# Weights' maxima over the partitions by a matmul with ones instead of GpSimd, in a fused cross-attention and low-rank expert kernel

## The chip, the cores and the metric

The kernel runs on one core of one Trainium2 chip. The metric is the device time of one launch in microseconds. Three runs of the kernel before gave 1652.97, 1649.21 and 1651.11 us; the median is 1651.11 us. The profile is of one further execution, of 1647.67 us, of which the span from the first to the last instruction is 1645.9 us.

## The reference, cut to what matters

There are 32 sequences of 128 tokens with 1024 features, each with a context of its own of the same shape. A layer norm is followed by grouped-query cross-attention (32 query heads, 8 key and value heads, 32 features each), a residual, a second layer norm, a router that takes 16 of 64 experts of rank 8, and a second residual.

```python
x = x + xattn(_layernorm(x), ctx, ctx, Wq, bq, Wk, bk, Wv, bv, Wo, bo)
x = x + ffn(_layernorm(x), A_w, B_w, Wq_w, keys)
# xattn: Q = query @ Wq + bq; K, V = key @ Wk + bk, value @ Wv + bv
#        w = softmax(Q K^T / sqrt(32)); y = w V; return y @ Wo + bo
# ffn:   scores = (x @ Wq_w.T) @ keys.T                  # 64 experts
#        gate = softmax over the 16 largest scores, scattered back to 64
#        z = (x @ A_w.T).reshape(.., 64, 8) * gate[.., None]
#        return z.reshape(.., 512) @ B_w.T * 2.0
```

## The kernel before, in words

A tile is one sequence, 128 tokens on the 128 partitions. The 32 tiles pass through a software pipeline of five stages: `n` (layer norm and split of x and the context), `a` (queries, keys, values), `b` (scores, softmax, probabilities times values), `c` (output projection and first residual), `d` (second layer norm, router, experts, second residual). Iteration i works on stage a of tile i, b of tile i-1, c of tile i-2 and d of tile i-3, and prepares tile i+1. Iterations -1, 0, 1 and 2 are written out straight, 3 to 29 are a hardware loop (`STEADY`, L50), 30 to 34 are straight again. Each engine has a program of its own that runs strictly in order; semaphores tie the five together.

Every matmul is done in two halves: a tensor is split into a high float16 part and a float16 remainder, and three products (high by high, high by low, low by high) are added in PSUM. A weight is scaled by a power of two before it is split. For that the kernel needs the weight's largest absolute value over all 128 partitions:

- `weight_max` (VectorE, L691) takes the maximum of a pair of 128x512 blocks on each partition, into a column of `amax`.
- `weight_max_all` (GpSimd, L1303) spreads the maximum over the partitions with one `partition_all_reduce` into `amax_all`.
- `weight_scale` (VectorE, L696) reduces `amax_all` to one column, `peak`, and makes from it the power of two and its inverse, `undo` and `apply`: four small operations.
- `weight_high` (ScalarE, L1098) writes the high part of a block, and for the expert weights A and B also the scaled block; the low part is made by VectorE (`weight_low`, L710) for Wq and Wo and by GpSimd (L1308) for A and B. The parts overwrite the raw weight a few blocks behind.

Five weights go through this: Wq (`WQ`) at the end of iteration -1, the router (`WR`, folded with the expert keys by TensorE in `fold_router`, L632) from the end of iteration 0, Wo (`WO`) in iterations 0 to 2, A (`WA`) and B (`WB`) in iterations 1 and 2. `split_jobs` (L264) says which blocks are handled beside which of the eight head slots of an iteration. `peak` and what follows sits in `scale_job` and `router_weight` of VectorE.

A head slot g of stage b works on one key and value head: TensorE makes four score blocks (L611), VectorE takes their maxima and turns them into the exponential's bias (`head_max`, L800 to L813), ScalarE takes four exponentials (L1162) and copies the high part (L1150), GpSimd subtracts for the low part (L1349), a DMA transpose from SyncE's queue brings the probabilities to `pt` (L404), TensorE multiplies them with the values two slots later (L627 to L629), VectorE divides (`head_out`, L815). `head_max` of slot 0 needs `exp_scale`, which GpSimd makes at the head of an iteration (`tile_scales`, L1325, L1337).

TensorE walks 56 steps an iteration (`iteration`, L665): scores every seventh, and in between the steps of the linear layers, Q0 and Q1 (steps 0 to 15), A (16 to 23, stage d), keys and values (24 to 31), B (32 to 39, stage d), output (40 to 55), with turns (transposes) at given steps; `X0` at step 8 turns the second layer norm's result. At the end of iteration 2 it waits for the last low blocks of the router, A and B (L680 to L683), before iteration 3, the first with a stage d.

SyncE's queue issues the loads, the transposes and `stack_queries` (L406), which copies the query parts to `qt` in three slots of four small DMAs for each half of the heads.

Of the kernel before, what the change touches and what calls it, by code (L numbers as in the profile page):

```python
# [29 lines left out]
P = 128  # L30
# [19 lines left out]
STEADY = (3, TILES - 2)  # L50
# [61 lines left out]
def xattn_ffn_kernel(nc, x, ctx_t, wq, bq, wkv, bkv, wo, bo, a, b, wr, keys_t, out):  # L112
    with ExitStack() as stack:
# [31 lines left out]
        amax, amax_all = ({n: sb(f"{name}{n}", [P, PAIRS[n] + (n == WQ)]) for n in PAIRS} for name in ("amax", "amax_all"))  # L145
# [59 lines left out]
        def bank(name):  # L205
# [15 lines left out]
        w_max_all, w_peak, w_low, w_undo, w_apply = ({n: sem(f"w_{name}{n}") for n in PAIRS} for name in (  # L221
            "max_all", "peak", "low", "undo", "apply"))
# [41 lines left out]
        def split_jobs(i, g):  # L264

            first = ([("max", WO, 4), ("max", WO, 5), ("max", WO, 6), ("max", WO, 7)],
                     [("scale", WO), ("split", WO, 0, 1)],  # L270
                     [("split", WO, 2, 3)],
                     [("split", WO, 4, 5)],
                     [("split", WO, 6, 7), ("max", WA, 0)],
                     [("split", WO, 8, 9), ("max", WA, 1)],
                     [("split", WO, 10, 11), ("max", WA, 2)],
                     [("split", WO, 12, 13), ("max", WA, 3)])
            second = ([("scale", WA), ("split", WO, 14, 15), ("max", WB, 0)],
                      [("split", WA, 0, 1), ("max", WB, 1)],
                      [("split", WA, 2, 3), ("max", WB, 2)],
                      [("split", WA, 4, 5), ("max", WB, 3)],  # L280
                      [("split", WA, 6, 7)],
                      [("scale", WB), ("split", WB, 0, 2)],
                      [("split", WB, 3, 5)],
                      [("split", WB, 6, 7)])
# [77 lines left out]
        def _(sp):  # L362
# [60 lines left out]
            def iteration(i):  # L423
# [43 lines left out]
                if "a" in on:  # L467
                    stack_queries(i, on, 0, 1)
                turn_probs(on, 4)
                if "a" in on:  # L470
                    stack_queries(i, on, 0, 2)
# [20 lines left out]
        def _(pe):  # L492
# [42 lines left out]
            def linear_step(i, on, step):  # L535
# [21 lines left out]
                if unit == 4 and "d" in on:  # L557
                    if k % ZT == 0:
                        pe.wait_ge(*turned(i, "z"))
                    project(i, f"B{k // ZT}", zt_h, zt_l, high[WB], low[WB], k % ZT, ZT - 1, k)  # L560
# [7 lines left out]
            def turn_step(i, on, name):  # L568
# [15 lines left out]
                elif name == "k":  # L584
                    pe.wait_ge(k_hi, on["a"] + 1)
                    pe.wait_ge(k_lo, on["a"] + 1)
                    turn_stack(i, name, k_stack, 0)
                elif name == "S":
                    pe.wait_ge(*turned(i, "X0"))
# [42 lines left out]
            def fold_router():  # L632

                pe.wait_ge(w_loaded[WR, 0], 16)
                pe.wait_ge(keys_loaded, 16)
                for h in range(2):
# [8 lines left out]
                m.then_inc(fold_ready, 1)  # L645

# [18 lines left out]
            def iteration(i):  # L665
# [4 lines left out]
                for step in range(STEPS):  # L670
# [4 lines left out]
                    if step % SLOT == 4:  # L675
                        times_values(on, step // SLOT)
                    linear_step(i, on, step)
                if at(i, 0):
# [10 lines left out]
        def _(dve):  # L689
# [5 lines left out]

            def weight_scale(n):  # L696

                one = slice(n, n + 1)
                dve.wait_ge(w_max_all[n], 1)
                dve.tensor_reduce(peak[:, one], amax_all[n][:, :], AX_X, ALU.max).then_inc(w_peak[n], 1)  # L700
# [17 lines left out]
            def fold_router():  # L718
# [7 lines left out]
                weight_max(WR, 0, wr_keys)  # L726

            def router_weight():
                weight_scale(WR)
# [4 lines left out]
            def query_weight():  # L734
# [5 lines left out]
                for j in range(PAIRS[WQ]):  # L740
                    pair_max(WQ, j)
                weight_scale(WQ)
# [260 lines left out]
            def iteration(i):  # L1003
# [8 lines left out]
                head_max(on, 0)  # L1012
                scale_job(i, 0)
# [7 lines left out]
                weight_job(i, 0)  # L1021
                head_max(on, 1)
# [30 lines left out]
                head_out(i, on, 3)  # L1053
                weight_job(i, 3)
                if d:
                    turn_low(i, "z", zt_h[:, :, :], zt_l[:, :, :])
# [17 lines left out]
                if at(i, 0):  # L1074
                    pair_max(WO, 2)
                    pair_max(WO, 3)
# [20 lines left out]
        def _(act):  # L1097
# [88 lines left out]
            def out_high(i, on):  # L1186
# [5 lines left out]
                if not at(i, 2):  # L1192
                    act.wait_ge(ot_turned, 32 * on["c"])
                act.wait_ge(o_done, 8 * on["c"] + 8)
# [15 lines left out]
            def iteration(i):  # L1210
# [27 lines left out]
                if d:  # L1238
                    turn_high(i, "X0", x1t_h[:, 0:4, :])
# [49 lines left out]
        def _(pool):  # L1289
# [61 lines left out]
            def iteration(i):  # L1351
# [6 lines left out]
                if at(i, 1):  # L1358
                    weight_max_all(WO)
                if at(i, 2):  # L1360
                    weight_low(WA, 0, 1)
# [8 lines left out]
                for g in range(1, 3):  # L1370
                    probs_low(on, g)
                if n:
                    pool.wait_ge(xn_hi, on["n"] + 1)
                    pool.tensor_tensor(xn_l, x_in[:, :], xn_h, ALU.subtract).then_inc(xn_lo, 1)
                if at(i, 2):
                    weight_low(WA, 2, 3)
                probs_low(on, 3)
                if at(i, 2):
                    weight_low(WA, 4, 5)
                    weight_max_all(WB)  # L1380
                probs_low(on, 4)
                if at(i, 2):
                    weight_low(WA, 6, 7)
                probs_low(on, 5)
                if at(i, 2):
                    weight_low(WB, 0, 2)
# [3 lines left out]
                if at(i, 2):  # L1390
                    weight_low(WB, 3, 5)
                probs_low(on, 6)
                if at(i, 2):
                    weight_low(WB, 6, 6)
                probs_low(on, 7)
                if at(i, 2):
                    weight_low(WB, 7, 7)
                if in_tail(i) and c:
                    norm_rstd(1, on["c"])
                if at(i, 0):  # L1400
                    weight_max_all(WR)
                if at(i, 1):
                    weight_max_all(WA)
                if at(i, FIRST):
                    weight_max_all(WQ)
# [29 lines left out]
```

## Time and profile before

| | before |
|---|---|
| runs, us | 1649.21, 1651.11, 1652.97 |
| profiled execution, us | 1647.67 |
| its span, us | 1645.9 |
| TensorE matmul busy | 1474.1 us, 90% |
| VectorE, ScalarE, GpSimd busy | 70%, 51%, 36% |
| mean granted TensorE clock | 0.962 of full speed |

The span falls in three parts. Up to 70 us the weights come in, iteration -1 prepares Wq and iteration 0 makes the first queries, keys and values. From 70 to 214.5 us run the iterations 1 and 2, in which stages b and c join and Wo, the router, A and B are prepared. From 214.5 us on an iteration of full work takes about 46 us, and the last 100 us empty the pipeline. A profile's row gives the start, the duration, the engine, the line, the operation with output and input, the count, and in brackets the idle time of the engine ahead of it with what ended it; "issue" is a wait that nothing in the trace explains.

### The profile page before, as it was taken

How to read it: one execution, taken by the hardware profiler on the slowest of the kernel's cores; microseconds unless marked ns; L12 is line 12 of the kernel's file. 1: busy time of each engine (PE TensorE's matmuls, PEld its weight loads, DVE VectorE, ACT ScalarE, POOL GpSimd, SP SyncE). 2: the span in 40 equal slices, each digit the busy share in tenths (PEclk: the TensorE clock that was granted, in tenths of full speed). 3: DMA queues.
4: the chain of work that ended last, by engine and by line, in shares of the span. 5: the costliest groups of instructions: out<-in, count | busy, mean ns of one | idle time of the engine just before them, and what ended most of it. 6: DMA issues, size and time to landing. Idle time of an engine off the chain costs nothing.

```text
span 1645.9 us, 44311 instructions
## 1 busy us (share of the span) xinstructions
PE 1474.1 (90%) x15800; PEld 1033.3 (63%) x15800; DVE 1160.1 (70%) x2424; ACT 845.1 (51%) x1736; POOL 599.0 (36%) x548
## 2 busy tenths in 40 slices
PE   2734589999999999999999999999999999999877
PEld 2624366676666677676666777667666667766533
DVE  6465457777777777777777777777777787777553
ACT  4154655555555555555555555555555555555430
POOL 2222643334333334434333333433433343443220
PEclk9767799999999999999999999999999999999899
DMA  9432455556555555555655555555655555555340
GB/s 362 138 75 57 81 105 126 137 128 147 136 125 124 130 134 123 133 130 137 143 127 129 134 126 136 118 135 126 146 137 131 123 137 129 130 123 116 91 94 26
DMA packets 463364, 209.25 MB, mean 127 GB/s; under 512 B 420283, under 2 KB 444987, under 8 KB 461660
## 3 DMA queue, kind: packets, MB, share of 16 engines
q1 hardware_dynamic: 463324, 208.72, 53.5%
q8 instruction: 24, 0.39, 0.1%
q14 instruction: 16, 0.13, 0.0%
HBM read 66.01 MB, written 16.78 MB: 50 GB/s over the span
## 4 chain that ended last, share of the span: by engine, by line
issue 25%; PE 24%; DVE 17%; POOL 10%; ACT 10%; DMA 7%; SPq 4%; POOLq 1%; ACTq 0%; DVEq 0%
PE lin L516 16%; DMA pt<-wkv_raw 6%; ACT wkv_raw L1162 6%; POOL wkv_raw L1349 4%; SPq L447 4%; POOL ctx_l L1389 4%; PE lin L531 4%; DVE score_max L807 3%; DVE exp_bias L812 3%; DVE b_space L835 2%; PE turn L498 2%; DVE k_stack L859 2%; ACT wkv_raw L1150 2%; DVE kv L852 1%; DVE kv_max L854 1%
## 5 line engine op out<-in xcount | busy, mean ns | idle before, releaser
L1162 ACT ACTIVATE wkv_raw<-scores,exp_bias,exp_scale 128x128 f32<-128x128 f32 x1024 | 384.7, 457 | 439.7 <-DVE exp_bias L812 438.9
L1349 POOL TENSOR_TENSOR wkv_raw<-wkv_raw 128x512 f16<-128x512 f32 x256 | 298.1, 1165 | 703.3 <-ACT wkv_raw L1150 696.3
L531 PE MATMUL lin<-xt_h,wq_space 128*128 128x128 f16 x4096 | 381.5, 221 | 0.9 <-DVE wq_space L712 0.9
L531 PE MATMUL lin<-xt_l,wq_space 128*128 128x128 f16 x2048 | 367.9, 221 | 0.0
L516 PE MATMUL lin<-wo_space,wkv_raw 128*128 128x512 f16 x1536 | 365.5, 381 | 1.3 <-DMA wkv_raw<-b_space 1.3
L531 PEld LDWEIGHTS lin<-xt_h,wq_space 128*128 128x128 f16 x4096 | 320.4, 99 | 1.8 <-DVE wq_space L712 1.2
L812 DVE TENSOR_SCALAR exp_bias<-score_max,exp_scale 128x4 f32<-128x4 f32 x256 | 203.7, 796 | 46.9 <-POOL exp_scale L1337 18.6
L516 PEld LDWEIGHTS lin<-wo_space,wkv_raw 128*128 128x128 f16 x1536 | 142.0, 98 | 148.3 <-issue 3.7
L531 PEld LDWEIGHTS lin<-xt_l,wq_space 128*128 128x128 f16 x2048 | 203.0, 99 | 0.0
L516 PE MATMUL lin<-b_space 128*128 128x512 f16 x768 | 187.9, 385 | 1.4 <-DVE b_space L797 1.4
L807 DVE TENSOR_REDUCE score_max<-scores 128x4 f32<-128x512 f32 x256 | 174.8, 683 | 18.2 <-PE scores L611 15.1
L516 PE MATMUL lin<-a_space 128*128 128x512 f16 x768 | 183.5, 382 | 3.3 <-DVE a_space L797 2.6
L627 PE MATMUL pv<-v_parts,pt 128*128 128x33 f16 x1024 | 105.3, 179 | 89.4 <-DMA pt<-wkv_raw 57.6
L1150 ACT ACTIVATE wkv_raw<-wkv_raw 128x512 f16<-128x512 f32 x256 | 161.3, 630 | 24.1 <-DMA pt<-wkv_raw 0.5
L627 PEld LDWEIGHTS pv<-v_parts,pt 128*128 128x128 f16 x1024 | 86.5, 96 | 128.4 <-DMA pt<-wkv_raw 72.9
L516 PE MATMUL lin<-wkv_h,ctx_h 128*128 128x512 f32 x256 | 117.3, 458 | 3.3 <-issue 3.3
L516 PEld LDWEIGHTS lin<-a_space 128*128 128x128 f16 x768 | 70.3, 98 | 74.0 <-issue 3.6
L516 PEld LDWEIGHTS lin<-b_space 128*128 128x128 f16 x768 | 70.2, 98 | 71.8 <-issue 5.9
L611 PE MATMUL scores<-wkv_raw,qt 96*128 96x128 f16 x1024 | 102.1, 223 | 10.7 <-POOL b_space L1312 7.2
L611 PEld LDWEIGHTS scores<-wkv_raw,qt 96*128 96x128 f16 x1024 | 74.9, 99 | 57.1 <-issue 17.7
L822 DVE RECIPROCAL inv_sum<-pv 128x4 f32<-128x4 f32 x256 | 44.6, 174 | 91.0 <-PE pv L629 90.4
L516 PE MATMUL lin<-wkv_l,ctx_h 128*128 128x512 f32 x256 | 104.1, 407 | 0.0
(134 smaller groups left out, 2458.4 us busy)
## 6 DMA issues: line engine op xcount, KB each, us to landing
x_in<-x SPq DMA_DIRECT2D x32, 512.0 KB, 3.8
ctx_raw<-ctx_t SPq DMA_DIRECT2D x32, 512.0 KB, 3.9
qt<-qf_h SPq DMA_DIRECT2D x512, 32.0 KB, 1.9
wq_space<-x SPq DMA_DIRECT2D x31, 512.0 KB, 3.5
out<-wo_space SPq DMA_DIRECT2D x31, 512.0 KB, 2.9
qt<-qf_l SPq DMA_DIRECT2D x256, 32.0 KB, 2.4
wq_space<-wq SPq DMA_DIRECT2D x4, 1024.0 KB, 10.1
wo_space<-wo SPq DMA_DIRECT2D x4, 1024.0 KB, 9.5
```

The lines of the kernel that those rows point to most:

```text
L447: sp.dma_start_transpose(dst[:, :, :], src).then_inc(ot_turned, 16)
L516: m = pe.matmul(lin[b][:, :], lhs[:, k, :], rhs[:, block, :], start=(k == 0 and n == 0), stop=(k == last and n == 2))
L531: m = pe.matmul(dst, w[:, KT * h + n, e * P:(e + 1) * P], t[:, n, :], start=False, stop=(n == KT - 1 and p == 2))
L611: m = pe.matmul(scores[g % 2][:, j * P:(j + 1) * P], qt[:, j, g, :], kt[:, g, :], start=True, stop=True)
L627: pe.matmul(dst[:, 0:DH + 1], pt[:, par, j, :], v_parts[:, head, 0:DH + 1], start=True, stop=False)
L807: dve.tensor_reduce(score_max[:, par, :], heads, AX_X, ALU.max).then_inc(s_maxed, 1)
L812: dve.tensor_scalar(exp_bias[:, par, :], score_max[:, par, :], exp_scale[:, 0:1], -1.0, ALU.mult, ALU.mult).then_inc(s_biased, 1)
L822: dve.reciprocal(inv_sum[:, par, :], pv_heads[:, :, DH]).then_inc(sum_inverted, 1)
L1150: act.activation(p_h[par], probs[:, par, :], ACT.Copy).then_inc(p_hi, 1)
L1162: e = act.activation(probs[:, g % 2, head], scores[g % 2][:, head], ACT.Exp, bias=exp_bias[:, g % 2, j:j + 1], scale=exp_scale[:, 0:1])
L1349: pool.tensor_tensor(p_l[par], probs[:, par, :], p_h[par], ALU.subtract).then_inc(p_lo, 1)
L1389: pool.tensor_tensor(ctx_l[:, :, :], ctx_raw[:, :, :], ctx_h[:, :, :].bitcast(F32), ALU.subtract).then_inc(ctx_split, 1)
```

## The change

1. The GpSimd all-reduce is gone. A new `weight_spread` on VectorE reduces `amax` to one column `top` and multiplies it with the identity, which gives a 128x128 bfloat16 matrix with the partitions' maxima on its diagonal. TensorE multiplies it with a matrix of ones (`weight_peak`), so that each partition of `lin[2]` holds all 128 maxima, and `weight_scale` reduces these 128 columns instead of `amax_all`.
2. The five weights pass through one PSUM bank in a fixed order (WQ, WR, WO, WA, WB); TensorE does the five matmuls at given places: WQ at the end of iteration -1, WR and WO ahead of steps 1 and 8 of iteration 1, WA ahead of its step 29, WB ahead of step 8 of iteration 2.
3. `split_jobs` is shifted: all of Wo's maxima are taken in iteration 0 (six in its slot 6), A's in slots 0, 2 and 3 of iteration 1, B's in its slots 4 to 7; A's split begins in slot 0 of iteration 2, B's scale is taken in slot 3 instead of 5, and B's split begins in slot 4.
4. Iteration 3 leaves the loop and is written out. The wait for the router, A and B at the end of iteration 2 becomes waits at their use in iteration 3: the router ahead of turn `S`, A and B block by block ahead of each step; ScalarE gets two waits before it overwrites the spare rooms of A and B.
5. In iteration 0 the second and third slot of `stack_queries` for the first half follow the first at once, ahead of the transposes of the next tile.

```diff
-STEADY = (3, TILES - 2)
+STEADY = (4, TILES - 2)
...
-            first = ([("max", WO, 4), ("max", WO, 5), ("max", WO, 6), ("max", WO, 7)],
+            first = ([("max", WA, 0), ("max", WA, 1)],
                      [("scale", WO), ("split", WO, 0, 1)],
-                     [("split", WO, 2, 3)],
-                     [("split", WO, 4, 5)],
-                     [("split", WO, 6, 7), ("max", WA, 0)],
...
+                     [("split", WO, 2, 3), ("max", WA, 2)],
+                     [("split", WO, 4, 5), ("max", WA, 3)],
+                     [("split", WO, 6, 7), ("max", WB, 0)],
...
-            second = ([("scale", WA), ("split", WO, 14, 15), ("max", WB, 0)],
-                      [("split", WA, 0, 1), ("max", WB, 1)],
...
-                      [("scale", WB), ("split", WB, 0, 2)],
-                      [("split", WB, 3, 5)],
+            second = ([("scale", WA), ("split", WO, 14, 15), ("split", WA, 0, 0)],
+                      [("split", WA, 1, 2)],
+                      [("split", WA, 3, 4)],
+                      [("scale", WB), ("split", WA, 5, 6)],
+                      [("split", WA, 7, 7), ("split", WB, 0, 0)],
+                      [("split", WB, 1, 3)],
+                      [("split", WB, 4, 5)],
                       [("split", WB, 6, 7)])
...
# TensorE
+            PEAK_AT = {(1, 1): WR, (1, 8): WO, (1, 29): WA, (2, 8): WB}
+            def weight_peak(n):
+                at_n = PEAKS.index(n)
+                if n == WR:
+                    pe.wait_ge(fold_kept, 1)
+                if at_n:
+                    pe.wait_ge(w_peak[PEAKS[at_n - 1]], 1)
+                pe.wait_ge(w_spreaded, at_n + 1)
+                pe.matmul(lin[2][:, 0:P], ones16[:, :], w_spread[:, :], start=True, stop=True).then_inc(w_max_all, 1)
...
-                if at(i, 2):
-                    pe.wait_ge(w_lo[WR], 1)
-                    pe.wait_ge(w_lo[WA], BLOCKS[WA])
-                    pe.wait_ge(w_lo[WB], BLOCKS[WB])
+                    if at(i, 3):
+                        pe.wait_ge(w_peak[WB], 1)
+                        pe.wait_ge(w_lo[WA], k + 1)
...
# VectorE
+            def weight_spread(n):
+                one = slice(n, n + 1)
+                at_n = PEAKS.index(n)
+                dve.wait_ge(w_max[n], PAIRS[n] + (n == WQ))
+                dve.tensor_reduce(top[:, one], amax[n][:, :], AX_X, ALU.max).then_inc(w_top, 1)
...
+                dve.tensor_tensor(w_spread[:, :], ident16[:, :], top[:, one].broadcast_to([P, P]), ALU.mult).then_inc(w_spreaded, 1)
...
-                dve.tensor_reduce(peak[:, one], amax_all[n][:, :], AX_X, ALU.max).then_inc(w_peak[n], 1)
+                dve.tensor_reduce(peak[:, one], lin[2][:, 0:P], AX_X, ALU.max).then_inc(w_peak[n], 1)
...
# GpSimd
-            def weight_max_all(n):
-                pool.wait_ge(w_max[n], PAIRS[n] + (n == WQ))
-                pool.partition_all_reduce(amax_all[n][:, :], amax[n][:, :], P, bass.bass_isa.ReduceOp.absmax).then_inc(w_max_all[n], 1)
...
# SyncE, iteration 0
+                if at(i, 0):
+                    stack_queries(i, on, 0, 1)
+                    stack_queries(i, on, 0, 2)
```

## Rows read from the trace of the kernel before

**Rows 1.** Page, chain that ended last: shares of the span by engine.

```profile
issue 25%; PE 24%; DVE 17%; POOL 10%; ACT 10%; DMA 7%; SPq 4%; POOLq 1%; ACTq 0%; DVEq 0%
```

**Rows 2.** By stretch: length; PE, PEld, DVE, ACT, POOL busy (count); clock; DMA share, GB/s.

```profile
70.00:214.50 144.50, 70.33 (x746) 55.01 (x744) 72.94 (x143) 75.03 (x144) 54.04 (x51) 0.71 0.32 67
308.50:354.40 45.90, 45.02 (x500) 31.74 (x498) 35.27 (x75) 24.85 (x52) 17.86 (x17) 1.00 0.57 129
1500.00:1546.00 46.00, 45.51 (x499) 31.91 (x498) 28.75 (x69) 23.39 (x51) 13.37 (x14) 1.00 0.45 101
```

**Rows 3.** Timeline of GpSimd (POOL): all-reduces and the operations that follow them.

```profile
79.10 0.18 POOL L1337 TENSOR_TENSOR exp_scale<-kv_undo,exp_const 128x1 f32<-128x1 f32 x1 [7.18 <-issue]
...
89.15 0.39 POOL L1306 PARTITION_ALL_REDUCE amax_all<-amax  x1 [6.02 <-issue]
97.05 0.59 POOL L1323 TENSOR_TENSOR rstd<-var_eps,minus_half 128x1 f32<-128x1 f32 x1 [7.51 <-issue]
...
184.96 0.40 POOL L1306 PARTITION_ALL_REDUCE amax_all<-amax  x1 [6.30 <-issue]
```

**Rows 4.** Chain of waits, start of the span: start, duration, what.

```profile
19.41 2.79 issue
```

**Rows 5.** Timeline of ScalarE: exponentials of six head slots, iterations 1 to 3.

```profile
79.72 1.51 ACT L1162 ACTIVATE wkv_raw<-scores,exp_bias,exp_scale 128x128 f32<-128x128 f32 x4 [17.68 <-DVE exp_bias L812]
...
132.13 1.51 ACT L1162 ACTIVATE wkv_raw<-scores,exp_bias,exp_scale 128x128 f32<-128x128 f32 x4 [2.47 <-DVE exp_bias L812]
...
150.09 1.51 ACT L1162 ACTIVATE wkv_raw<-scores,exp_bias,exp_scale 128x128 f32<-128x128 f32 x4 [14.51 <-DVE exp_bias L812]
...
184.27 1.50 ACT L1162 ACTIVATE wkv_raw<-scores,exp_bias,exp_scale 128x128 f32<-128x128 f32 x4 [0.81 <-DVE exp_bias L812]
...
200.15 1.48 ACT L1162 ACTIVATE wkv_raw<-scores,exp_bias,exp_scale 128x128 f32<-128x128 f32 x4
...
216.25 1.51 ACT L1162 ACTIVATE wkv_raw<-scores,exp_bias,exp_scale 128x128 f32<-128x128 f32 x4 [4.61 <-DVE exp_bias L812]
```

**Rows 6.** Timeline of VectorE (DVE), iterations 1 and 2: waits and Wo's maxima.

```profile
79.37 0.23 DVE L812 TENSOR_SCALAR exp_bias<-score_max,exp_scale 128x4 f32<-128x4 f32 x1 [7.41 <-POOL exp_scale L1337]
79.51 4.59 DVE L693 TENSOR_REDUCE amax<-wo_space 128x1 f32<-128x1024 f32 x4
...
89.57 0.16 DVE L700 TENSOR_REDUCE peak<-amax_all 128x1 f32<-128x8 f32 x1 [4.54 <-POOL amax_all L1306]
...
97.67 1.65 DVE L790 TENSOR_SCALAR x_in<-x_in,mean_var,rstd 128x1024 f32<-128x1024 f32 x1 [2.98 <-POOL rstd L1323]
...
149.75 0.23 DVE L812 TENSOR_SCALAR exp_bias<-score_max,exp_scale 128x4 f32<-128x4 f32 x1 [11.22 <-POOL exp_scale L1337]
```

**Rows 7.** Timeline, iteration 0: the keys' maxima, spread and multiplied with ones.

```profile
56.56 0.42 DVE L859 TENSOR_TENSOR k_stack<-ident,kv_max 128x256 bf16<-128x256 f16 x1
57.13 0.27 PE L582 MATMUL turn<-k_stack,ones 128*128 128x256 bf16 x1 [2.15 <-DVE k_stack L859]
57.44 0.42 DVE L867 TENSOR_REDUCE kv_max_all<-turn 128x2 f32<-128x256 f32 x1 [0.45 <-PE turn L582]
```

**Rows 8.** Page, costliest groups: first matmul of the keys' and values' steps.

```profile
L516 PE MATMUL lin<-wkv_h,ctx_h 128*128 128x512 f32 x256 | 117.3, 458 | 3.3 <-issue 3.3
```

**Rows 9.** Timeline of SyncE's queue, iteration 0: query stacking and the next transposes.

```profile
40.19 2.93 SPq L420 DMA_DIRECT2D qt<-qf_h  x4
50.82 1.25 SPq L462 DMA_TRANSPOSE xt_h<-xn  x1
```

**Rows 10.** Timeline of ScalarE, iteration 2: first operation of B's split, context copy.

```profile
188.12 0.70 ACT L1103 ACTIVATE b_space<-b_space,apply 128x512 f16<-128x512 f32 x1
...
199.20 1.04 ACT L1274 ACTIVATE ctx_h<-ctx_raw 128x1024 fp32r<-128x1024 f32 x1
```

**Rows 11.** Timeline of TensorE (PE): first scores of iteration 3.

```profile
214.51 0.61 PE L611 MATMUL scores<-wkv_raw,qt 96*128 96x128 f16 x4 [7.24 <-POOL b_space L1312]
```

**Rows 12.** Chain of waits, iteration 3: turn X0.

```profile
223.33 0.44 PE turn L498 x4
```

More of the change, by code:

```diff
@@ L144, in xattn_ffn_kernel @@
         PAIRS = {WQ: 8, WO: 8, WA: 4, WB: 4, WR: 1}
-        amax, amax_all = ({n: sb(f"{name}{n}", [P, PAIRS[n] + (n == WQ)]) for n in PAIRS} for name in ("amax", "amax_all"))
+        PEAKS = (WQ, WR, WO, WA, WB)
+        amax = {n: sb(f"amax{n}", [P, PAIRS[n] + (n == WQ)]) for n in PAIRS}
+        top = sb("top", [P, 5])
+        w_spread = sb("w_spread", [P, P], BF16)
         bq_rows = sb("bq_rows", [P, D // P])
@@ L220, in xattn_ffn_kernel @@
         w_max, w_hi, w_lo = ({n: sem(f"w_{name}{n}") for n in PAIRS} for name in ("max", "hi", "lo"))
-        w_max_all, w_peak, w_low, w_undo, w_apply = ({n: sem(f"w_{name}{n}") for n in PAIRS} for name in (
-            "max_all", "peak", "low", "undo", "apply"))
+        w_peak, w_low, w_undo, w_apply = ({n: sem(f"w_{name}{n}") for n in PAIRS} for name in ("peak", "low", "undo", "apply"))
+        w_top, w_spreaded, w_max_all = (sem(n) for n in ("w_top", "w_spreaded", "w_max_all"))
         w_scaled = {n: sem(f"w_scaled{n}") for n in (WA, WB)}
@@ L466, in iteration @@
                 turn_probs(on, 3)
-                if "a" in on:
+                if "a" in on and not at(i, 0):
                     stack_queries(i, on, 0, 1)
                 turn_probs(on, 4)
-                if "a" in on:
+                if "a" in on and not at(i, 0):
                     stack_queries(i, on, 0, 2)
@@ L588, in turn_step @@
                 elif name == "S":
+                    if at(i, 3):
+                        pe.wait_ge(w_lo[WR], 1)
                     pe.wait_ge(*turned(i, "X0"))
@@ L676, in iteration @@
                         times_values(on, step // SLOT)
+                    if isinstance(i, int) and (i, step) in PEAK_AT:
+                        weight_peak(PEAK_AT[i, step])
                     linear_step(i, on, step)
+                if at(i, FIRST):
+                    weight_peak(WQ)
                 if at(i, 0):
                     fold_router()
-                if at(i, 2):
-                    pe.wait_ge(w_lo[WR], 1)
-                    pe.wait_ge(w_lo[WA], BLOCKS[WA])
-                    pe.wait_ge(w_lo[WB], BLOCKS[WB])
             engine_loop(pe, iteration)
@@ L741, in query_weight @@
                     pair_max(WQ, j)
+                weight_spread(WQ)
                 weight_scale(WQ)
@@ L1012, in iteration @@
                 head_max(on, 0)
+                if at(i, 1):
+                    weight_scale(WR)
+                    weight_spread(WO)
                 scale_job(i, 0)
@@ L1021, in iteration @@
                 weight_job(i, 0)
+                if at(i, 2):
+                    weight_spread(WB)
                 head_max(on, 1)
@@ L1053, in iteration @@
                 head_out(i, on, 3)
+                scale_job(i, 3)
                 weight_job(i, 3)
+                if at(i, 1):
+                    weight_spread(WA)
                 if d:
@@ L1074, in iteration @@
                 if at(i, 0):
-                    pair_max(WO, 2)
-                    pair_max(WO, 3)
+                    for j in range(2, 8):
+                        pair_max(WO, j)
                 weight_job(i, 6)
@@ L1193, in out_high @@
                     act.wait_ge(ot_turned, 32 * on["c"])
+                if at(i, 3):
+                    act.wait_ge(w_lo[WB], BLOCKS[WB])
                 act.wait_ge(o_done, 8 * on["c"] + 8)
@@ L1238, in iteration @@
                 if d:
+                    if at(i, 3):
+                        act.wait_ge(w_lo[WA], BLOCKS[WA])
                     turn_high(i, "X0", x1t_h[:, 0:4, :])
@@ L1371, in iteration @@
                     probs_low(on, g)
+                if at(i, 2):
+                    weight_low(WA, 1, 2)
                 if n:
@@ L1375, in iteration @@
                 if at(i, 2):
-                    weight_low(WA, 2, 3)
+                    weight_low(WA, 3, 4)
                 probs_low(on, 3)
                 if at(i, 2):
-                    weight_low(WA, 4, 5)
-                    weight_max_all(WB)
+                    weight_low(WA, 5, 6)
                 probs_low(on, 4)
                 if at(i, 2):
-                    weight_low(WA, 6, 7)
+                    weight_low(WA, 7, 7)
+                    weight_low(WB, 0, 0)
                 probs_low(on, 5)
                 if at(i, 2):
-                    weight_low(WB, 0, 2)
+                    weight_low(WB, 1, 3)
                 if n:
```

36 lines of the change are left out of this document (16 added, 20 removed).

## The prediction, made before the change was run

> **What bounds the kernel now.** The chain of waits comes first: its largest share, 25%, is "issue", time that nothing in the trace explains [rows 1]. The stretches say where to look. From 70 to 214.5 us TensorE is busy 70.33 of 144.50 us at a mean clock of 0.71; in the loop TensorE is busy 45.02 of 45.90 us at full clock [rows 2]. So from iteration 3 on TensorE sets the pace, which the change leaves alone, and what it can move lies in the first 214.5 us, in iterations 1 and 2 above all, where VectorE (72.94 us) and ScalarE (75.03 us) are half idle too.
>
> The timeline of GpSimd shows why. An all-reduce is busy 0.4 us, but GpSimd stands still 6.02 us before it and 7.51 us after it, with nothing named [rows 3]: 6.02 + 0.39 + 7.51 = 13.9 us for Wo. B's has 6.30 us ahead of it [rows 3], and the rest of its pattern and all of A's are alike. For the router only the second half is left, 7.18 us up to `exp_scale` [rows 3]; for Wq 2.79 us lie in the chain ahead of the all-reduce [rows 4]. In all about 3 + 7.6 + 3 x 13.8 = 52 us of standing still. GpSimd also makes `exp_scale`, the norm's `rstd` and each head's low probabilities, in order, so the engines wait behind it: VectorE 7.41, 4.54, 2.98 and 11.22 us [rows 6].
>
> The Trainium skill, GPSIMD Engine Reference, section 2.1 Instruction dispatch, says that the first call to freshly loaded code pays about 6 us with no instruction of its own in the profile. The row agrees with 6.02 and 6.30 us on the way in; the 7.51 us on the way out is as large, and at 6 us a call the three crossings of iterations 1 and 2 would give back at most 18 us, a time of about 1651 - 18 - 3 = 1630. I go by the rows, which show both ways.
>
> **The change part by part.** The exponentials of the head slots are the mile-stones [rows 5]: 79.72 (iteration 1, slot 0), 132.13 (slot 7), 150.09 (iteration 2, slot 0), 184.27 (slot 5), 200.15 (slot 6), 216.25 (iteration 3, slot 0).
>
> What the new way costs. The nearest rows are the keys' maxima, which take the same way with 256 columns: spread 0.42, matmul 0.27, reduction from PSUM 0.42 us, from 56.56 to 57.86, 1.3 us [rows 7]. With half the columns and one small reduction (`top`) ahead I take 1.1 us from the last maximum to `peak` (bounds 0.8 and 1.8), 0.5 of it new work for VectorE.
>
> *Up to 79.72.* Wq: 2.79 + 0.4 us go [rows 3, 4], 1.1 come: -2.1. All of this start hangs on the scaled Wq, so the gain travels. The bias of slot 0 no longer waits 7.41 us for GpSimd [rows 6]. Against it four of Wo's maxima move from behind that bias (4.59 us [rows 6]) ahead of it, and ahead of VectorE's copies for the router fold, so TensorE's fold and its first scores come that much later: +4.6, and +0.5 for the router's spread. Sum -2.1 - 7.4 + 4.6 + 0.5 = -4.4 (bounds -7 and -1).
>
> The query stacking: eight DMAs at 2.93 us per four [rows 9], 5.9 us, move past the transposes. The queue is idle from 43.12 to 50.82 [rows 9], 7.7 us, and both ends shift with Wq, so they fit. Nothing waits for them early, since TensorE's first scores stand behind the fold: 0; if the cover failed, up to 5.9.
>
> *79.72 to 132.13, 52.4 us.* Slot 0: four maxima at 1.15 become two, -2.3; the router's scale (four operations, 0.7) and Wo's spread come in, +1.2. The waits of 4.54 and 2.98 us go [rows 6]. One maximum of A now stands in slots 2 and 3, +2.3; the router's scale leaves slot 2, -0.7; A's spread adds 0.5. New is a wait: TensorE stops ahead of step 29 for A's spread, and behind it stand three steps of keys and values of three matmuls each, 9 x 0.46 = 4.1 us [rows 8], for whose bank VectorE waits before it can divide and go on to slot 5. About 2.5 us are covered by slot 4's maximum and bias: +1.5. Sum -6.0; of this I take -3.5, as TensorE's sixteen query steps, which start later behind the fold, and ScalarE's copies are next late in slots 1 and 2 (bounds -7.5 and +1). Running: -7.9.
>
> *132.13 to 150.09, 18.0 us.* VectorE waits 11.22 us for `exp_scale` [rows 6], which stood behind A's all-reduce. That goes; what is left, 6.7 us, is the length of a slot in this stretch (52.4 / 7 = 7.5 with its stalls). -11.2 (bounds -12 and -9). Running: -19.1.
>
> *150.09 to 184.27, 34.2 us.* B's four maxima leave VectorE, -4.6, but here ScalarE's splits of A, GpSimd's low parts and the transposes of the probabilities take turns, so I count half, -2.3; B's spread +0.5; TensorE's stop ahead of step 8 for it holds Q1 and with it slot 2, +1.3. -0.5 (bounds -5 and +3). Running: -19.6.
>
> *184.27 to 200.15, 15.9 us.* The stall around B's all-reduce goes. Next late is ScalarE: 3.9 us to the first operation of B's split [188.12 in rows 10], then three blocks of B at two operations of 0.7, 4.2, and the context's copy, 1.04 [rows 10]: 9.1 us. -6.8 (bounds -10 and -3). Running: -26.4.
>
> *200.15 to 216.25, 16.1 us.* TensorE's wait of 7.24 us ahead of iteration 3 [rows 11] goes with edit 4, but `exp_scale` stands on GpSimd behind B's last low block, so the first bias of iteration 3 still waits for it. Slot 6 has two blocks of B instead of three, -1.4; slot 7 to slot 0: exponentials 1.51 [rows 5] and the copy behind them 0.7, two blocks 2.8, their last low block 1.2, scales and bias 0.9, 7.1 us where the remaining 9 us stood: -1.9. -3.3 (bounds -7.2 and 0). Running: -29.7.
>
> *To turn X0.* It comes 7.1 us after that exponential [rows 5, 12], as TensorE started iteration 3 late and cold. With TensorE ahead, the second norm's chain (statistics, `rstd`, the norm) is next, about 4.6 us: -2.5 (bounds -2.6 and 0). Running: -32.2. From X0 on TensorE sets the pace as before.
>
> *The peel.* In 46.00 us of the written-out iterations 30 and 31 TensorE is idle for 0.49 us, in 45.90 us of the loop for 0.88 [rows 2]: neither form shows a gap of its own, so one more written-out iteration costs between -0.4 and +0.4 us, and I take 0. The waits on A, B and the router in iteration 3 find their blocks done.
>
> Sum: 1647.67 - 32 = 1615.5 us against the profiled execution. That lies 3.4 us under the median of the runs; against the median, which I forecast, 1651 - 32 = **1619 us**. The bounds added up give about 1637 and 1604.
>
> **The rivals.**
>
> *Hidden anyway, gain 14 to 26, time about 1630.* The stalls are covered by the split work: in iterations 1 and 2 VectorE and ScalarE hand Wo's and A's blocks to and fro in each slot, and what piled up behind a stall ran fast after it. For it: my bounds 1 and 3 on the stretches of slots. Against: in the long stalls VectorE was idle for the whole wait, 7.41 and 11.22 us [rows 6].
>
> *All of it, gain 38 to 50.* All 52 us of standing still were on the path, less the new way's 5 x 1.1: 1605. For it: both engines are half idle in this stretch [rows 2], so the slots could close up. Against: four maxima and three stops of TensorE stay in the way.
>
> *The gaps stay.* If GpSimd stood still not for the all-reduce but for what follows it (`exp_scale`, `rstd`), only busy time would be exchanged, 0.4 [rows 3] for 1.1 us, and five weights would cost 5 x 0.7 = 3.5 us: 1654.6. Against: all of the gaps stand beside L1306 [rows 3], and the loop, which runs the same small operations, leaves TensorE no such gap [rows 2]. The Trainium skill, GPSIMD Engine Reference, section 4.1 Engine selection, points this way: it gives reductions over partitions to GpSimd. The rows around the 0.4 us speak against it here.
>
> *Slower: stops of TensorE in a ring with VectorE.* TensorE runs in order, so a weight's matmul ahead of step 29 holds the keys' steps until VectorE has worked through its list; VectorE then waits for these steps. Each of the four placed matmuls costs one such round. Four rounds of over 8 us, 32 in all, would eat the gain: 1655 and more. I price a round at 1.3 to 4.1 us, two of the four near 0, so this decides only if a slot's whole list of 7.5 us stood ahead of each spread.
>
> **How the numbers follow.** Forecast (gain 26 to 38): 0.68. Hidden: 0.14. All of it: 0.11. Gaps stay: 0.03. Ring: 0.04. Within 0.2% (3.3 us, about what a measurement here can tell from none) no case lies squarely; I give it 0.02, out of hidden and gaps. Faster 0.93, same 0.02, slower 0.05. The range takes in most of hidden and all of it: 1604 to 1633, leaving out about 0.15.
>
> **What would show it.** No idle of 6 to 7 us marked "issue" on GpSimd; the first exponential of iteration 1 near 75 us, of iteration 2 near 131, of iteration 3 near 187; TensorE's idle time in iterations 1 and 2, 74 us now [rows 2], shrunk by about 28 us; VectorE waiting for TensorE's keys (L852's counterpart) after step 29 for 1 to 3 us; the loop as full as now. I am wrong if the exponentials of iteration 1 keep their distances, if GpSimd keeps its gaps, or if TensorE's idle share of the loop changes.

## The result, and the profile after

The changed kernel took 1622.39 us in the median of four runs (1620.27 to 1624.08), beside 1651.16 us for the kernel before: ratio 0.9832, 95% interval 0.982 to 0.9845, 28.8 us less. The profiled execution took 1623.61 us, its span is 1621.5 us, against 1647.67 and 1645.9 us.

The page's chain that ended last has less "issue" than [rows 1]:

```profile
PE 25%; issue 22%; DVE 19%; ACT 10%; POOL 9%; DMA 8%; SPq 6%; POOLq 1%; ACTq 0%; DVEq 0%
```

Busy time by stretch (columns as in [rows 2]). The first line is iterations 1 and 2, which answer to the 144.50 us of [rows 2]; the second is one of the loop.

```profile
74.00:183.10 109.10, 69.35 (x752) 55.04 (x752) 72.98 (x147) 70.10 (x136) 47.03 (x39) 0.73 0.38 82
300.00:345.90 45.90, 44.94 (x495) 31.64 (x494) 35.26 (x75) 25.04 (x53) 17.70 (x16) 1.00 0.58 132
```

The two iterations need 109 us instead of 144, with the same 73 us of work on VectorE and somewhat less on ScalarE (70 instead of 75 us) and GpSimd (47 instead of 54). TensorE's idle time in them fell from 74 to 40 us, by 34 where 28 was forecast, and the mean granted clock there has hardly moved (0.73 against 0.71). Not all of this is gain, as the two iterations now begin 4 us later (at 74.0, not 70.0): iteration 3 begins 31 us earlier. The loop is as full as before, 44.94 of 45.90 us.

GpSimd's timeline shows what has become of the gaps of [rows 3]. `exp_scale` of iteration 1 is ready at 62.4, where it came at 79.3; that of iteration 2 follows the last head's low part at once. Nothing of 6 or 7 us marked "issue" is left on GpSimd in iterations 1 and 2:

```profile
62.25 0.19 POOL L1384 TENSOR_TENSOR exp_scale<-kv_undo,exp_const 128x1 f32<-128x1 f32 x1
...
131.01 0.64 POOL L1378 TENSOR_TENSOR wo_scale<-v_undo,undo 128x1 f32<-128x1 f32 x1
131.60 0.71 POOL L1384 TENSOR_TENSOR exp_scale<-kv_undo,exp_const 128x1 f32<-128x1 f32 x1
```

The mile-stones of [rows 5], the exponentials on ScalarE, same six slots:

```profile
77.15 1.50 ACT L1210 ACTIVATE wkv_raw<-scores,exp_bias,exp_scale 128x128 f32<-128x128 f32 x4 [15.51 <-DVE exp_bias L852]
...
127.58 1.50 ACT L1210 ACTIVATE wkv_raw<-scores,exp_bias,exp_scale 128x128 f32<-128x128 f32 x4 [2.47 <-DVE exp_bias L852]
...
134.47 1.50 ACT L1210 ACTIVATE wkv_raw<-scores,exp_bias,exp_scale 128x128 f32<-128x128 f32 x4 [3.44 <-DVE exp_bias L852]
...
169.95 1.50 ACT L1210 ACTIVATE wkv_raw<-scores,exp_bias,exp_scale 128x128 f32<-128x128 f32 x4 [1.35 <-DVE exp_bias L852]
...
177.47 1.48 ACT L1210 ACTIVATE wkv_raw<-scores,exp_bias,exp_scale 128x128 f32<-128x128 f32 x4
...
189.54 1.50 ACT L1210 ACTIVATE wkv_raw<-scores,exp_bias,exp_scale 128x128 f32<-128x128 f32 x4 [1.96 <-DVE exp_bias L852]
```

Turn X0 of iteration 3 stands in the chain of waits at

```profile
193.60 1.12 PE turn L504 x4
```

| stretch, us | before | forecast | after |
|---|---|---|---|
| start to iteration 1, slot 0 | 79.7 | 75.3 | 77.2 |
| to iteration 1, slot 7 | 52.4 | 48.9 | 50.4 |
| to iteration 2, slot 0 | 18.0 | 6.8 | 6.9 |
| to iteration 2, slot 5 | 34.2 | 33.7 | 35.5 |
| to iteration 2, slot 6 | 15.9 | 9.1 | 7.5 |
| to iteration 3, slot 0 | 16.1 | 12.8 | 12.1 |
| to turn X0 | 7.1 | 4.6 | 4.1 |
| X0 to the end of the span | 1422.6 | 1422.6 | 1427.9 |

Up to X0 29.7 us are saved, 32.2 were forecast. In this execution 5.3 us are lost again behind X0, where the work is the same as before. Between the two profiled executions the gain is therefore only 24.1 us; 28.8 us is that between the medians.

### The profile page after: what moved, and what is told of

It is laid out like the page before. It is cut to its first block, busy times and chain, and to the rows that moved or that the text cites. A ratio compares the mean times of both kernels' runs of the same rounds, so it can differ in the third digit from the quotient of the medians.

```text
span 1621.5 us, 44215 instructions
## 1 busy us (share of the span) xinstructions
PE 1475.2 (91%) x15805; PEld 1034.7 (64%) x15805; DVE 1164.0 (72%) x2434; ACT 843.8 (52%) x1736; POOL 595.9 (37%) x543
## 4 chain that ended last, share of the span: by engine, by line
PE 25%; issue 22%; DVE 19%; ACT 10%; POOL 9%; DMA 8%; SPq 6%; POOLq 1%; ACTq 0%; DVEq 0%
PE lin L522 17%; DMA pt<-wkv_raw 7%; ACT wkv_raw L1210 6%; SPq L450 5%; POOL wkv_raw L1396 4%; POOL ctx_l L1436 3%; PE lin L537 3%; DVE score_max L847 3%; DVE exp_bias L852 3%; DVE b_space L875 2%; PE turn L504 2%; DVE k_stack L899 2%; ACT wkv_raw L1198 2%; DVE xn L830 1%; ACT qf_h L1232 1%
## 5 line engine op out<-in xcount | busy, mean ns | idle before, releaser
L847 DVE TENSOR_REDUCE score_max<-scores 128x4 f32<-128x512 f32 x256 | 175.1, 684 | 13.4 <-PE scores L624 10.4
L640 PE MATMUL pv<-v_parts,pt 128*128 128x33 f16 x1024 | 105.4, 179 | 47.6 <-DMA pt<-wkv_raw 40.1
L624 PEld LDWEIGHTS scores<-wkv_raw,qt 96*128 96x128 f16 x1024 | 74.7, 99 | 50.4 <-issue 10.4
L641 PE MATMUL pv<-v_parts,pt 128*128 128x32 f16 x1024 | 103.7, 178 | 0.0
L642 PE MATMUL pv<-v_parts,pt 128*128 128x33 f16 x1024 | 103.7, 178 | 0.0
```

The costliest lines, as they stand in the source:

```text
L624: m = pe.matmul(scores[g % 2][:, j * P:(j + 1) * P], qt[:, j, g, :], kt[:, g, :], start=True, stop=True)
L640: pe.matmul(dst[:, 0:DH + 1], pt[:, par, j, :], v_parts[:, head, 0:DH + 1], start=True, stop=False)
L641: pe.matmul(dst[:, 0:DH], pt[:, par, j, :], v_parts[:, head, DH + 1:2 * DH + 1], start=False, stop=False)
L642: m = pe.matmul(dst[:, 0:DH + 1], pt[:, par, GROUP + j, :], v_parts[:, head, 0:DH + 1], start=False, stop=True)
L847: dve.tensor_reduce(score_max[:, par, :], heads, AX_X, ALU.max).then_inc(s_maxed, 1)
```

## The experiments

### The matmul with ones alone, and all the rest alone

Edits 1 and 2 alone: the kernel before with `weight_spread` and `weight_peak`; its lists of maxima and splits, the loop from iteration 3, the wait at the end of iteration 2 and the query stacking stay.

```diff
-                pool.partition_all_reduce(amax_all[n][:, :], amax[n][:, :], P, bass.bass_isa.ReduceOp.absmax).then_inc(w_max_all[n], 1)
+            PEAK_AT = {(1, 1): WR, (1, 8): WO, (2, 1): WA, (2, 33): WB}
```

> The kernel before with edits 1 and 2 alone: maxima over partitions by the matmul with ones, the old order of maxima and splits, no peel, no late waits, no early stacking (A's and B's matmuls stand where the old order needs them, ahead of steps 1 and 33 of iteration 2). Theory S (GpSimd's standing still around each all-reduce was the loss): the waits of 11.2 us for exp_scale and of 9 us in slot 6 of iteration 2 are gone, only what the late waits give stays away; about 23 us under the kernel before, 1628 (1622 to 1634). Rival R (the new order of the work and the late waits give most, the all-reduces were mostly covered): within 8 us of the kernel before, 1643 or more.

Measured: 1617.22 us (1613.15 to 1619.47) beside 1648.51, ratio 0.981 (0.9785 to 0.9835). Rival R is out by 26 us, and theory S was too careful (below its 1622): the matmul alone gives all that the whole change gives.

Edits 3, 4 and 5 alone, with the five all-reduces back:

```diff
-                dve.tensor_reduce(peak[:, one], lin[2][:, 0:P], AX_X, ALU.max).then_inc(w_peak[n], 1)
+                dve.tensor_reduce(peak[:, one], amax_all[n][:, :], AX_X, ALU.max).then_inc(w_peak[n], 1)
...
+                pool.partition_all_reduce(amax_all[n][:, :], amax[n][:, :], P, bass.bass_isa.ReduceOp.absmax).then_inc(w_max_all[n], 1)
```

> The changed kernel with the five all-reduces on GpSimd put back (edits 3, 4 and 5 alone; B's stands in iteration 2 ahead of slot 3, where its scale is now taken). Theory S: the gaps of 6 and 7 us come back, and only the late waits ahead of iteration 3 give something, 3 to 7 us; 1646 (1641 to 1651). Rival R: most of the gain stays, 1632 or less.

Measured: 1650.02 us beside 1648.51, ratio 1.0007 (0.9993 to 1.0021): nothing. The 3 to 7 us that theory S gave the late waits are not there, but the gaps are back on GpSimd as it asked, here B's:

```profile
178.47 0.40 POOL L1320 PARTITION_ALL_REDUCE amax_all<-amax  x1 [5.92 <-issue]
185.60 2.44 POOL L1326 TENSOR_TENSOR a_space<-a_space 128x512 f16<-128x512 f32 x2 [6.74 <-issue]
```

So the gain is the matmul's. The first of these two was then run again beside the unaltered changed kernel.

> The changed kernel unaltered, beside the other three of this call. About 28 us under the kernel before of this call (ratio 0.983). If theory C holds (the 5.6 us that its first trace lost in the last 100 us came of the clock in that one execution), the stretch behind iteration 31 is 3 us or more shorter here than in that trace; if it belongs to the kernel, it is as long.

> The matmul with ones alone (edits 1 and 2 in the old order of the work), beside the changed kernel. Theory P (edits 3 to 5 cost as much as they give: Wo's maxima ahead of the fold and TensorE's stop ahead of step 29 against the late waits): 1 to 5 us under the changed kernel. Rival (edits 3 to 5 give the 3 to 7 us that I priced for the late waits): over it by 1 us or more.

Measured: changed kernel 1617.92 us (ratio 0.9835, 0.9821 to 0.9848), matmul alone 1617.13 us (0.9827, 0.9812 to 0.9841), kernel before 1645.27. The two lie 0.8 us apart, which these runs can't tell from none, so both theory P and its rival, each of which asked for 1 us or more, miss: edits 3 to 5 together neither give nor cost anything measurable. The two traces show that their parts cancel. The changed kernel is 2.1 us later at the first exponential (74.89 against 72.84), 2.7 us longer in iteration 1 up to slot 7 (50.5 against 47.8) and 2.3 us longer in slots 0 to 5 of iteration 2 (36.5 against 34.2), and 6.8 us shorter from slot 6 of iteration 2 to turn X0 (16.1 against 22.9). X0 comes at 192.4 and 192.7 us.

### What a crossing costs

One all-reduce that nobody reads, put back at the end of iteration 1:

```diff
+                if at(i, 1):
+                    pool.wait_ge(w_max[WA], PAIRS[WA])
+                    for n in range(1):
+                        if n:
+                            pool.wait_ge(extra_done, n)
+                        pool.partition_all_reduce(extra[:, :], amax[WA][:, :], P, bass.bass_isa.ReduceOp.absmax).then_inc(extra_done, 1)
```

> The changed kernel with one all-reduce that nobody reads, of A's maxima, at the end of iteration 1 on GpSimd. Theory S (a crossing costs about 6 us in and 7 us out, and exp_scale of iteration 2 stands behind it): GpSimd still for 13 to 14 us, the first exponential of iteration 2 11 to 12 us later, and 9 to 12 us more in all; 1632 (1630 to 1634). Rival (only the 0.4 us of busy time count, or later stretches take the delay up): under 4 us, 1626 or less.

Measured: 1630.07 us, ratio 0.9912 (0.9887 to 0.9936) against 0.9832 without it, some 12 us more. GpSimd's timeline:

```profile
134.97 0.40 POOL L1452 PARTITION_ALL_REDUCE extra<-amax  x1 [5.86 <-issue]
142.50 0.18 POOL L1380 TENSOR_TENSOR wo_scale<-v_undo,undo 128x1 f32<-128x1 f32 x1 [7.13 <-issue]
```

The same two idle times as in [rows 3], 5.86 + 0.40 + 7.13 = 13.4 us, and slot 7 to slot 0 takes 17.6 us (125.7 to 143.3) where the changed kernel takes 6.9: 10.7 us later, a little less than theory S's 11 to 12. Two of them in a row:

```diff
+                    for n in range(2):
+                        if n:
+                            pool.wait_ge(extra_done, n)
+                        pool.partition_all_reduce(extra[:, :], amax[WA][:, :], P, bass.bass_isa.ReduceOp.absmax).then_inc(extra_done, 1)
```

> As the run with one all-reduce, but two of them one behind the other at the same place. Theory S (it is the crossing that costs, not the all-reduce): 0.4 to 1.5 us more than with one, 1633. Rival (each all-reduce costs its 13 us): 13 us more than with one, 1645.

Measured: 1633.45 us, ratio 0.9922 (0.9906 to 0.9939), and in the trace

```profile
138.11 0.88 POOL L1452 PARTITION_ALL_REDUCE extra<-amax  x2 [5.52 <-issue]
146.12 0.18 POOL L1380 TENSOR_TENSOR wo_scale<-v_undo,undo 128x1 f32<-128x1 f32 x1 [7.13 <-issue]
```

The second adds 0.48 us on GpSimd, and the slot is 17.8 us instead of 17.6. It is going over to the all-reduce and coming back that costs, once each, not the operation. The 3.4 us between the two medians are more than that; in the profiled executions the second kernel is 2.9 us late already at slot 0 of iteration 1, ahead of the place that differs.

The Trainium skill's GPSIMD Engine Reference, section 2.1 Instruction dispatch, has the way in (about 6 us for the first call to freshly loaded code, unseen as an instruction); the 5.5 to 6.3 us seen here agree with it, though that they are a load of code is not shown. The 6.7 to 7.5 us of the way back are as much again, and an estimate of one such load per call would have been half of what it cost.

### The late waits and the peel

```diff
-STEADY = (4, TILES - 2)
+STEADY = (3, TILES - 2)
...
+                if at(i, 2):
+                    pe.wait_ge(w_lo[WR], 1)
+                    pe.wait_ge(w_lo[WA], BLOCKS[WA])
+                    pe.wait_ge(w_lo[WB], BLOCKS[WB])
```

> The changed kernel with iteration 3 back in the loop and the wait for the router, A and B back at the end of iteration 2. Theory S: TensorE starts iteration 3 at about 189 us, behind B's last low block, instead of 183, cold, and turn X0 comes 2 to 5 us later; 1626 (1624 to 1628). Rival (the second norm's chain stands at X0 in any case and hides the late start): within 1 us of the changed kernel, 1622.

Measured: 1620.52 us, ratio 0.9829 (0.9805 to 0.9853), which is the changed kernel's 0.9832: theory S missed in the time. Its turn X0 comes at 197.07 us, 3.5 us later than the 193.60 above. The changed kernel had no run beside it, so the two were run again side by side:

> The changed kernel with iteration 3 in the loop and the wait at the end of iteration 2, beside the changed kernel. Theory L (turn X0 moves by 2 to 3 us, as its first trace shows, 197.55 against 194.81): 1.5 to 3.5 us over the changed kernel. Rival (the chain of iteration 3 or the loop takes it up): within 1 us.

Measured: 1620.73 us, ratio 0.985 (0.9836 to 0.9863), 2.8 us over the changed kernel's 1617.92, with intervals that overlap. TensorE's timeline shows the wait back:

```profile
191.19 0.61 PE L624 MATMUL scores<-wkv_raw,qt 96*128 96x128 f16 x4 [8.63 <-POOL b_space L1363]
...
199.72 0.65 PE L504 MATMUL turn<-ident,xn 128*128 128x128 f32 x4
```

Turn X0 then waits for nothing but TensorE's eight query steps, 8.5 us after a start at a granted clock of 0.50 (in the first 3.3 us, where 24 matmuls take 2.56 us; later they take 1.34 us at 1.00). From slot 6 of iteration 2 to X0 the two runs take 21.1 and 20.6 us, the changed kernel 16.1 in both its traces. So edit 4 does what it says at its place, 4 to 5 us there; the two runs put what of it reaches the end between 0 and 3 us, and part of the rest is lost behind X0, as told below.

### The query stacking

```diff
-                if at(i, 0):
-                    stack_queries(i, on, 0, 1)
-                    stack_queries(i, on, 0, 2)
...
-                if "a" in on and not at(i, 0):
+                if "a" in on:
                     stack_queries(i, on, 0, 1)
...
-                if "a" in on and not at(i, 0):
+                if "a" in on:
                     stack_queries(i, on, 0, 2)
```

> The changed kernel without edit 5 (second and third slot of the query stacking of iteration 0 where they were). Theory S: the first scores stand behind the router's fold in any case; 0 within 1 us, 1622. Rival: the stacked queries come late for the first scores, or the queue is blocked for the next transposes; 2 us or more slower, 1625.

Measured: 1619.33 us, ratio 0.9827 (0.9808 to 0.9847): no difference from the changed kernel's 0.9832 and 0.9835. The first scores stand behind the router's fold.

### TensorE's stops

```diff
-            PEAK_AT = {(1, 1): WR, (1, 8): WO, (1, 29): WA, (2, 8): WB}
+            PEAK_AT = {(1, 1): WR, (1, 8): WO, (1, 41): WA, (2, 17): WB}
```

In the changed kernel TensorE stands still at both places, and behind the first VectorE does. TensorE's timeline, then VectorE's:

```profile
103.04 0.27 PE L671 MATMUL lin<-w_spread,ones 128*128 128x128 bf16 x1 [7.04 <-DVE w_spread L733]
...
140.67 0.27 PE L671 MATMUL lin<-w_spread,ones 128*128 128x128 bf16 x1 [7.42 <-DVE w_spread L733]
```

```profile
107.36 0.69 DVE L892 TENSOR_TENSOR kv<-lin,bkv_all 128x512 f32<-128x512 f32 x1 [3.53 <-PE lin L522]
...
139.32 1.20 DVE L733 TENSOR_TENSOR w_spread<-ident,top 128x128 bf16<-128x128 f16 x1
...
141.23 1.52 DVE L852 TENSOR_SCALAR exp_bias<-score_max,exp_scale 128x4 f32<-128x4 f32 x1
```

> The changed kernel with the matmuls of A's and B's maxima moved behind the keys' steps (step 41 of iteration 1 instead of 29) and behind Q1 (step 17 of iteration 2 instead of 8). Theory T (my term of 1.5 and 1.3 us for TensorE's stops was too small: in the changed kernel TensorE is idle 7.04 and 7.42 us there and VectorE waits 3.5 us for the keys): 3 to 5 us faster than the changed kernel, 1618. Rival (other engines are next late there, the stops cost nothing): within 1 us, 1622.

Measured: 1615.6 us (1614.21 to 1616.51) beside 1646.4, ratio 0.9809 (0.9792 to 0.9825), by the ratios about 4 us under the changed kernel, though the intervals touch. Its trace splits the theory. VectorE no longer waits for the keys:

```profile
103.00 0.68 DVE L892 TENSOR_TENSOR kv<-lin,bkv_all 128x512 f32<-128x512 f32 x1
```

and slot 4 to slot 5 of iteration 1 takes 6.8 us (103.2 to 110.0) instead of 9.3. In iteration 2, slot 0 to slot 5 takes 35.4 us against 35.5: B's stop, for all its 7.42 us, cost nothing that can be seen there.

### Wo's maxima and the router's fold

```diff
+                for j in range(5, 8):
+                    pair_max(WO, j)
                 dve.wait_ge(fold_ready, 1)
...
-                    pair_max(WO, 0)
-                    pair_max(WO, 1)
+                    for j in range(5):
+                        pair_max(WO, j)
...
-                if at(i, 0):
-                    for j in range(2, 8):
-                        pair_max(WO, j)
```

> The changed kernel with Wo's maxima out of the way of the router's fold: five of them in slot 2 of iteration 0, where VectorE waits 3.9 us for the keys' bank, and three beside TensorE's fold. Theory F (the six maxima ahead of the fold set the start of iteration 1): the first exponential of iteration 1 comes 5 to 7 us earlier than its 77.15, and 4 to 6 us of it reach the end, 1617. Rival (TensorE's queries or the stacked second half of the queries are next late): under 2 us, 1621.

Measured: 1613.34 us (1609.65 to 1616.54), ratio 0.9792 (0.9767 to 0.9816), by the ratios some 6 us under the changed kernel, and the intervals do not meet. VectorE's timeline: the eight maxima now stand where it waited for TensorE, and the first exponential comes at 71.1 us, where the changed kernel's two traces have it at 77.15 and 74.89.

```profile
47.31 5.72 DVE L719 TENSOR_REDUCE amax<-wo_space 128x1 f32<-128x1024 f32 x5
...
64.18 3.45 DVE L719 TENSOR_REDUCE amax<-wo_space 128x1 f32<-128x1024 f32 x3
```

### A version that beats both

Both of the above, and GpSimd's last two low blocks of B moved behind the scales and the norm of iteration 3:

```diff
                     norm_rstd(1, on["d"])
+                if at(i, 3):
+                    weight_low(WB, 6, 7)
...
-                if at(i, 2):
-                    weight_low(WB, 6, 7)
```

> The changed kernel with both stops of TensorE moved, Wo's maxima out of the fold's way, and GpSimd's last two low blocks of B behind the scales and the norm of iteration 3. If the three add up (5 + 5 + 2 us): 10 to 13 us under the changed kernel. Rival (one takes the other's place, as ScalarE's splits set the slots): 6 us or less under it.

Measured: 1608.45 us (1604.66 to 1611.52) beside 1645.27, ratio 0.977 (0.9755 to 0.9785); 9.5 us under the changed kernel beside it (1617.92), 36.8 under the kernel before. That is just short of the 10 that adding up asked for, and above the rival's 6. The third part was not run by itself; in the trace slot 6 of iteration 2 to the first exponential of iteration 3 takes 10.0 us instead of 12.1, the 2 us that were expected of it.

## Why the forecast held, and where it did not

**The cause.** Right, and shown in both directions: with the all-reduces away everything else may stay as it was (1617.13 us), with them back everything else gives nothing (ratio 1.0007), and one put back costs 12 us, about what its crossing takes. Of "the gaps stay" nothing was seen. The rule of the Trainium skill beside it, GPSIMD Engine Reference, section 4.1 Engine selection, which gives reductions over partitions to GpSimd, does not hold for five small maxima in a kernel that uses GpSimd for other things between: the way by TensorE took 1.3 us from the end of Wq's last maximum (19.48) to the end of `peak` (1.1 forecast, within its bounds).

```profile
20.52 0.29 DVE L739 TENSOR_REDUCE peak<-lin 128x1 f32<-128x128 f32 x1 [0.45 <-PE lin L671]
```

**The size.** Up to X0 the terms of the sum missed by up to 1.8 us each, in both directions, and of some 8 us of misses 2.5 are left: that the total came so close is in part luck. The gain between the medians, 28.8 us and 27.4 in the repeat, lies in the forecast's 26 to 38; the 24.1 us between the two profiled executions do not, as the last stretch of the changed kernel became longer. Two sums of the forecast do not come out. The items for iteration 1 add up to -5.0, not -6.0; the -3.5 taken of it stands by itself. The bounds of the stretches add up to -51.3 and -9.0, which is 1600 and 1642 us, not 1604 and 1637.

**The stretch to iteration 2, slot 0**: 6.9 us, 6.8 forecast. There the whole 11.2 us of waiting went, with nothing late behind it.

**The start**: 4.4 us forecast, 2.6 measured in this trace and 4.8 in the repeat. The step that failed in this trace is "the gain travels". Wq is ready 2.2 us earlier (`peak` at 20.52 against 22.68), but ScalarE's copy of the second query half, which ends TensorE's sixteen query steps, comes at 43.86 against 44.32:

```profile
43.86 0.60 ACT L1232 ACTIVATE qf_h<-lin 128x512 f16<-128x512 f32 x1 [4.99 <-PE lin L537]
```

In the chain a group of 24 of those matmuls takes 2.56, then 2.23, then 1.34 us; before, it was 1.92, then 1.34. TensorE started earlier and ran longer at the slower pitch. The earlier start is not shown to be the reason: in the run with edits 3 to 5 alone TensorE starts no earlier than before (at 32.9 us, 32.4 before) and takes 2.56 and 2.25 us as well, and in the repeat only the first group is slow (2.49 us) and the copy comes at 42.93. Over the twelve traces with the matmul this copy stands anywhere between 42.1 and 44.2, in the two with all five all-reduces at 44.3 and 46.4: the lead is mostly kept in some executions and lost in others.

**Iteration 1**: the term for TensorE's stop ahead of step 29 was mis-sized, 1.5 us forecast, 3.53 us of waiting measured, and 2.5 us of it on the path by the run that moved the stop. That four of Wo's maxima ahead of the fold cost 4.6 us is borne out: counted from ScalarE's copy of the second query half, the run that moved them into VectorE's waiting has its first exponential 28.0 us later, the changed kernel 33.3 and 32.0 us in its two traces.

**Iteration 2, slots 0 to 5**: 0.5 us less forecast, 1.3 us more measured. Of my two costs there B's stop was worth nothing that the runs show; what I had not counted stands in the two lines of VectorE above. The spread of 128 columns takes 1.20 us, for the other weights 0.29, and the bias 1.52, which took 0.23 in [rows 6], while GpSimd runs a low part of A (139.22 to 140.37) and the residual's bias (140.33 to 142.72). The Trainium skill, SBUF — State Buffer, section SBUF: two separate sides, states that VectorE and GpSimd share one port pair that is held for a whole instruction; both ends fall together here to within 0.15 us. Edit 3 had moved A's first low block to that place. Slot 0 to slot 1 then takes 8.4 us in all ten traces with the matmul and edit 3, 6.8 before. That is not all of the miss: the whole stretch takes 34.2 us in two of these ten and 36.5 in the repeat, and what sets that apart is open.

**Slots 5 to 6**: 6.8 us less forecast, 8.4 measured. ScalarE reached B's three blocks 2.7 us after the start of the exponentials, not 3.9, as its copy of the keys ahead of them no longer waited 0.99 us for VectorE, and the blocks took 3.8 us, not 4.2.

**Late waits, X0**: 5.8 us forecast for the two stretches, 7.0 measured; that they are worth something at the end I took for granted, and the runs put it between 0 and 3 us.

**Behind X0**: "as before" failed in the trace. From X0 to ScalarE's output copy of iteration 32 the two executions take the same (1335.8 and 1336.1 us); from that copy to the end the changed kernel takes 5.6 us more. The line of the changed kernel, the kernel before, and the matmul alone (columns as in [rows 2]):

```profile
1529.40:1621.50 92.10, 70.23 (x453) 33.94 (x451) 38.60 (x94) 19.57 (x43) 11.41 (x11) 0.87 0.27 55
```

```profile
1559.40:1645.90 86.50, 67.09 (x453) 32.87 (x451) 38.48 (x94) 19.59 (x43) 11.43 (x11) 0.91 0.26 58
```

```profile
1527.30:1614.90 87.60, 65.24 (x451) 32.33 (x448) 39.15 (x94) 19.61 (x43) 11.45 (x11) 0.94 0.27 58
```

The work is the same, the granted clock is lower, and TensorE is busy 3.1 us longer than before. Theory C, that this was one execution's chance, is not borne out: the repeat of the changed kernel took 90.5 us there. Over 14 traces the stretch took 89.0 to 92.1 us in six, all of kernels with iteration 3 written out and no all-reduce, and 85.9 to 88.4 in the other eight. The clock is not the whole of it, as the run with TensorE's stops moved takes 89.0 us at 0.92 and the kernel before 86.5 at 0.91. What ties the last 90 us to the start of the program is open. It takes back part of what edit 4 gives: without the written-out iteration 3 the stretch took 86.7 and 88.4 us, with it, in the changed kernel, 92.1 and 90.5.

## What to carry to other kernels

Price a GpSimd all-reduce by the idle time on both sides of it, not by its busy time: here 13.1 to 13.9 us per excursion for 0.4 us of work, which a second call beside the first does not pay again. A matmul with ones on TensorE replaces it for about 1.3 us, but the matmul then stands in an in-order queue: put it behind work that others wait for, not ahead of it. And look for a place in an engine's waits for work that must move: eight maxima put into VectorE's idle time gave some 6 us, where edits 3 to 5 together gave nothing measurable.

## What was not expected of the hardware

A lead of 2.2 us at the start was in one execution nearly all lost to TensorE's slower pitch in its first matmuls (24 of them in 2.56 us instead of 1.34), and mostly kept in others. And small operations of VectorE of 0.23 to 0.29 us took 1.20 and 1.52 us beside GpSimd, four to seven times their length. That the bias can take longer was not new with the change: over its 256 executions in the kernel before, it takes 0.80 us in the mean.

```profile
L812 DVE TENSOR_SCALAR exp_bias<-score_max,exp_scale 128x4 f32<-128x4 f32 x256 | 203.7, 796 | 46.9 <-POOL exp_scale L1337 18.6
```
